# Lane numbers and a triangular mask read from PSUM in an on-chip edge ranking

## The chip, the cores and the metric

The kernel runs on one core of a Trainium2 chip. Its engines run at the same time, each with its own instruction queue: TensorE (PE in the profile; PEld is its weight load), VectorE (DVE), ScalarE (ACT), GpSimd (POOL) and SyncE (SP), which issues transfers. SBUF is the working memory, PSUM the eight banks of 128 x 512 float32 into which TensorE writes. The metric is the device time of one execution in microseconds (us); lower is better.

## The reference

Four graph layers run over one graph of 3125 nodes with 256 features and 100,000 edges. Each layer gathers node rows along the edges, weighs them, sums them by a node of each edge, and ends in a residual sum and a layernorm.

```
edge_index = stack([src, dst])
x = layernorm(x + L0(x, edge_index, edge_weight, ...))       # two graph convolutions, sums by dst
x = layernorm(x + L1(x, edge_attr_8, edge_attr_4, ...))      # edge MLP, sums by src
x = layernorm(x + L2(x, ..., edge_attr_3, edge_index))       # attention, softmax by dst
x = layernorm(x + L3(src, dst, x, ...))                      # degree-normalised sum by src
```

For example, the first layer's sums are these:

```
deg_out = segment_sum(edge_weight, src);  deg_in = segment_sum(edge_weight, dst)
norm = edge_weight * rsqrt(deg_out[src] * deg_in[dst] + 1e-12)
agg = segment_sum((x @ W)[src] * norm[:, None], dst)
```

The sums by segment need the edges in order of their source node for two layers and in order of their target node for the other two. The kernel makes both orders on the chip, and the change lies in that part alone.

## The kernel before, in words

Edges are laid out as 128 lanes of EJ = 784. A node number is called a key, and is split into its low seven bits (`key_lo`, 0 to 127) and the rest (`key_hi`, 0 to 24). Both are kept as bfloat16 in the SBUF buffer `big`. The work goes in batches of BJ = 16 edges a lane, so NBATCH = 49 batches for the source keys (k = 0) and 49 for the target keys (k = 1). In one batch:

- VectorE compares every key with the lane numbers 0 to 127 (`hot_lo`, L516, 16 x 128 results) and 0 to 24 (`hot_hi`, L517, 16 x 25), and multiplies the second with three parts of the edge weight (`hot_w`, L519). The lane numbers are `iota_b`, a bfloat16 row in the SBUF buffer `small`. A broadcast operand repeats the key along a row.
- VectorE then takes sixteen rows of all keys of an edge column (`bcast`, loaded by SyncE), marks the keys equal to the lane's own, masks them with the triangle `lower` (a float32 128 x 128 matrix in the SBUF buffer `wts`), and sums them (L526): so many equal keys stand in earlier lanes. Each of these instructions has a second record that reads its accumulator.
- Two comparisons like the first (`cnt_lo`, `cnt_hi`, L479 and L480) count keys: all 49 batches of the source keys run ahead of the source ranking, and those of the target keys one by one inside it.
- TensorE turns `hot_lo` over (L418, into halves of banks 1 and 7), adds up prefix counts over the batch (L425 and L428, banks 2 and 3), sums degrees (L433, bank 6) and counts (L397, bank 0), and picks each edge's prefix count (L446, `pick_tensor`). The picks of even batches go to bank 4 and those of odd ones to bank 5. ScalarE copies between these steps.
- VectorE multiplies the picks with `hot_hi` and reduces them to a row number for every edge (L535 to L550, `rows_vector`). The last of these instructions, L550, signals `rows_ready`.
- GpSimd issues, for each of the batch's sixteen edge columns, one indirect DMA (a scatter, L307) that writes 128 edge records to their rows in DRAM. All 784 scatters of the source side come before the 784 of the target side.

All queues are in the order in which the code is written. On VectorE a source batch is: rank batch b, count target batch b, make the rows of batch b - 1. On TensorE it is: rank b, count b, pick b. Semaphores hold an instruction until its inputs are there: L516 waits for the picks two batches back, L535 for the picks of its own batch, and a pick, from the third batch on, for the rows made two batches before, since they read the same bank.

When all source scatters have landed, the edge MLP of the second layer runs (`mlp_vector` starts it with L669; TensorE's last part of it, L748, releases VectorE's L675). It stands behind the ranking on VectorE's and TensorE's queues. The kernel goes on to the first layer when the MLP, all scatters and the block numbers are done; all engines meet there.

The logits stage, of which one group of rows below is, belongs to the third layer: GpSimd gathers node rows (L1509) while VectorE multiplies a PSUM bank with rows in SBUF (L1620).

Of the kernel before, what the change touches and what calls it, by code (L numbers as in the profile page):

```python
# [6 lines left out]
F32, I32, BF16 = mybir.dt.float32, mybir.dt.int32, mybir.dt.bfloat16  # L7
ALU, ACT, AX = mybir.AluOpType, mybir.ActivationFunctionType, mybir.AxisListType
# [5 lines left out]
P = 128  # L14
N, E, D = 3125, 100000, 256
NB = -(-N // P)
NPAD = NB * P
LAST = N - (NB - 1) * P
BJ = 16
EJ = up(-(-E // P), BJ)  # L20
# [66 lines left out]
def program(nc, t, out):  # L87
    with ExitStack() as ctx:
        v, a, pe, g, sp = nc.vector, nc.scalar, nc.tensor, nc.gpsimd, nc.sync
# [22 lines left out]
        ps = [ctx.enter_context(nc.psum_tensor(f"bank{i}", [P, 512], F32))[:, :] for i in range(8)]  # L112
# [14 lines left out]
        ident, iota = sb("ident", P), sb("iota", P)  # L127
        lane = sb("lane", 1)
# [10 lines left out]
        wts = sb("wts", 2432)  # L139
        small = sb("small", 800)  # L140
# [13 lines left out]
        def lanes(col, n, k):  # L154
            return col.rearrange("p (n o) -> p n o", o=1).to_broadcast([col.shape[0], n, k])

        def rows(row, n, k):
            return row.rearrange("p (o k) -> p o k", o=1).to_broadcast([row.shape[0], n, k])
# [15 lines left out]
        def then_v(ins):  # L174
            ins.then_inc(v_step.s, 1)
            v_step.over(1)
            v.wait_ge(v_step.s, v_step.n(0))
# [34 lines left out]
        rows_ready, fields_staged = signal("rows_ready"), signal("fields_staged")  # L212
# [14 lines left out]
        key_f = [take(EJ) for _ in range(2)]  # L227
        key_lo = [take(EJ // 2, BF16) for _ in range(2)]
# [33 lines left out]
        assert o + 3 <= ring.shape[1]  # L262
        HT = BJ // 2
        lane_hot = [cut(wts, k * HT * P, HT * P, HT, P) for k in range(2)]
        lower, left = wts[:, 2 * HT * P:2 * HT * P + P], wts[:, 0:EJ]
        ident_b = wts[:, 2 * HT * P + P:2 * HT * P + P + P // 2].bitcast(BF16)
        hot_bank = [ps[bank].bitcast(BF16) for bank in (1, 7)]
        ones, before, before32 = small[:, 0:P], small[:, P:2 * P], small[:, 2 * P:3 * P]
        iota_b = small[:, 3 * P:3 * P + P // 2].bitcast(BF16)
        o = 3 * P + P // 2  # L270
        nodes, start = small[:, o:o + NB], small[:, o + NB:o + 2 * NB]
        o += 2 * NB
# [164 lines left out]
        def pick_tensor(k, b):  # L437

            at_b = k * NBATCH + b
            pe.wait_ge(prefix_kept.s, at_b + 1)  # L440
            if at_b >= 2:
                pe.wait_ge(rows_ready.s, at_b - 1)
            for half in range(2):
                pe.wait_ge(lanes_hot.s, 2 * at_b + half + 1)
                for q in range(half * HT, (half + 1) * HT):
                    ins = pe.matmul(ps[4 + at_b % 2][:, q * NB:(q + 1) * NB], lane_hot[half][:, q - half * HT, :],  # L446
                                    snap[at_b % 2][:, q, :], start=True, stop=True)
                ins.then_inc(picks_done.s, 1)

        def prepare_tensor():  # L450
            for k in range(2):
                pe.wait_ge(keys_ready.s, k + 1)
                for q in range(7):
                    width = min(P, EJ - q * P)
                    ins = pe.transpose(ps[2 + 2 * k + q // 4][0:width, (q % 4) * P:(q % 4 + 1) * P],
                                       key_f[k][:, q * P:q * P + width], ident)
                ins.then_inc(key_turned.s, 1)
            for b in range(NBATCH):
                count_tensor(0, b)
            start_tensor(0)  # L460
            pe.wait_ge(key_kept.s, 2)
            for b in range(NBATCH):
                rank_tensor(0, b)
                count_tensor(1, b)
                pick_tensor(0, b)
            start_tensor(1)
            for b in range(NBATCH):
                rank_tensor(1, b)
                pick_tensor(1, b)
# [5 lines left out]
        def count_vector(k, b):  # L475
            js, at_b = slice(b * BJ, (b + 1) * BJ), k * NBATCH + b
            if at_b >= 2:
                v.wait_ge(counted_used.s, at_b - 1)
            v.tensor_tensor(cnt_lo[at_b % 2], rows(iota_b, BJ, P), lanes(key_lo[k][:, js], BJ, P), ALU.is_equal)  # L479
            v.tensor_tensor(cnt_hi[at_b % 2], rows(iota_b[:, 0:NB], BJ, NB), lanes(key_hi[k][:, js], BJ, NB),  # L480
                            ALU.is_equal).then_inc(counted_hot.s, 1)

        def start_vector(k, unit, ends):
# [28 lines left out]
        def rank_vector(k, b):  # L512
            js, at_b = slice(b * BJ, (b + 1) * BJ), k * NBATCH + b
            if at_b >= 2:
                v.wait_ge(picks_done.s, 2 * (at_b - 1))
            v.tensor_tensor(hot_lo[at_b % 2], rows(iota_b, BJ, P), lanes(key_lo[k][:, js], BJ, P), ALU.is_equal)  # L516
            then_v(v.tensor_tensor(hot_hi[at_b % 2], rows(iota_b[:, 0:NB], BJ, NB), lanes(key_hi[k][:, js], BJ, NB),  # L517
                                   ALU.is_equal))
            v.tensor_tensor(hot_w[at_b % 2], hot_hi[at_b % 2].rearrange("p j (o k) -> p j o k", o=1)  # L519
                            .to_broadcast([P, BJ, 3, NB]),  # L520
                            w_part[:, :, js].rearrange("p s (j o) -> p j s o", o=1).to_broadcast([P, BJ, 3, NB]),
                            ALU.mult).then_inc(ranked_hot.s, 1)
            v.wait_ge(bcast_in.s(at_b, 2), bcast_in.n(at_b, 2))
            for q in range(BJ):
                at_q = (at_b % 2) * BJ + q
                ins = v.scalar_tensor_tensor(out=bcast[at_b % 2][:, q, :], in0=bcast[at_b % 2][:, q, :],  # L526
                                             scalar=key_f[k][:, b * BJ + q:b * BJ + q + 1], in1=lower,
                                             op0=ALU.is_equal, op1=ALU.mult, accum_out=earlier[:, at_q:at_q + 1])
            ins.then_inc(bcast_used.s, 1)

        def rows_vector(k, b, chunks):
            js, at_b = slice(b * BJ, (b + 1) * BJ), k * NBATCH + b
            v.wait_ge(bcast_used.s, at_b + 1)
            v.wait_ge(picks_done.s, 2 * at_b + 2)
            then_v(v.tensor_tensor(picked_rows, hot_hi[at_b % 2],  # L535
                                   ps[4 + at_b % 2][:, 0:BJ * NB].rearrange("p (j k) -> p j k", j=BJ), ALU.mult))
            then_v(v.tensor_reduce(place, picked_rows, AX.X, ALU.add))
            then_v(v.tensor_tensor(place, place, earlier[:, (at_b % 2) * BJ:(at_b % 2 + 1) * BJ], ALU.add))
            then_v(v.tensor_copy(place_i, place))
            v.tensor_scalar(place_j, place_i, P - 1, None, ALU.bitwise_and)  # L540
            then_v(v.tensor_scalar(place_i, place_i, 7, None, ALU.logical_shift_right))
            v.tensor_copy(place_lo, place_j)
            then_v(v.tensor_copy(place_hi, place_i))
            padded = max(0, EF - b * BJ)
            if padded < BJ:
                n = BJ - padded
                then_v(v.tensor_scalar(place[:, 0:n], iota[:, 0:n], float(P * chunks + b * BJ + padded - EF), pad_lane,
                                       ALU.add, ALU.mult))
                then_v(v.tensor_tensor(place_hi[:, padded:BJ], place_hi[:, padded:BJ], place[:, 0:n], ALU.add))
            v.scalar_tensor_tensor(out=row_of[k][:, js], in0=place_lo, scalar=float(chunks), in1=place_hi,  # L550
                                   op0=ALU.mult, op1=ALU.add).then_inc(rows_ready.s, 1)
# [11 lines left out]
        def prepare_vector():  # L563
# [9 lines left out]
            v.wait_ge(made.s, 2)  # L573
            v.tensor_scalar(ident, iota, lane[:, 0:1], None, ALU.is_equal)
            v.tensor_scalar(before, iota, lane[:, 0:1], None, ALU.is_gt)
            v.tensor_scalar(lower, iota, lane[:, 0:1], None, ALU.is_lt)
            v.tensor_scalar(pad_lane, lane, float(P - 1), None, ALU.is_equal)
            v.tensor_scalar(ident_b, iota, lane[:, 0:1], None, ALU.is_equal)
            then_v(v.tensor_copy(iota_b, iota))
            ins = v.tensor_copy(before32, before)  # L580
            then_v(ins)
            for q in range(3):
# [13 lines left out]
            for k in range(2):  # L596
                v.wait_ge(key_turned.s, k + 1)
                for q in range(7):
                    width = min(P, EJ - q * P)
                    ins = v.tensor_copy(turned_key[k][0:width, q * P:(q + 1) * P],  # L600
                                        ps[2 + 2 * k + q // 4][0:width, (q % 4) * P:(q % 4 + 1) * P])
                ins.then_inc(key_kept.s, 1)
            for b in range(NBATCH):
                count_vector(0, b)
# [1338 lines left out]
```

## Time and profile before

| | |
|---|---|
| median of 3 runs | 10299.16 us (10285.93 to 10341.33) |
| profiled execution | 10339.75 us |
| its span, first to last instruction | 10337.7 us |
| PE busy | 7330.4 us (71%) |
| VectorE busy | 6850.3 us (66%) |
| GpSimd busy | 6842.7 us (66%) |
| ScalarE busy | 3628.8 us (35%) |
| mean granted TensorE clock | 0.792 |

The profile is one execution; its own time and its span are 2 us apart. Shares of busy time are means over the whole program, whose layers have different limits, so a stage is read from its own stretch of the trace. The stages that matter here lie in the first quarter: counting the source keys (about 22 to 160 us), ranking the source keys (to about 830), ranking the target keys (to about 1390) and the rest of the scatters (to 2485). A duration in a timeline row is that of one instruction, or of a run of like ones where a count follows. "issue" is time in which an engine waited for nothing that the profile shows.

### The profile page before, as it was taken

How to read it: one execution, taken by the hardware profiler on the slowest of the kernel's cores; microseconds unless marked ns; L12 is line 12 of the kernel's file. 1: busy time of each engine (PE TensorE's matmuls, PEld its weight loads, DVE VectorE, ACT ScalarE, POOL GpSimd, SP SyncE). 2: the span in 40 equal slices, each digit the busy share in tenths (PEclk: the TensorE clock that was granted, in tenths of full speed). 3: DMA queues.
4: the chain of work that ended last, by engine and by line, in shares of the span. 5: the costliest groups of instructions: out<-in, count | busy, mean ns of one | idle time of the engine just before them, and what ended most of it. 6: DMA issues, size and time to landing. Idle time of an engine off the chain costs nothing. (4 is left out here: it accounts for less than half of the span.)

```text
span 10337.7 us, 138240 instructions
## 1 busy us (share of the span) xinstructions
PE 7330.4 (71%) x31552; PEld 4649.3 (45%) x31552; DVE 6850.3 (66%) x22268; ACT 3628.8 (35%) x10969; POOL 6842.7 (66%) x7181
## 2 busy tenths in 40 slices
PE   4778858830555568877677777577777789968886
PEld 3666734420444433333411113455555568843332
DVE  9999930001777755555599996499999987763334
ACT  1112227730222210000377776255555567720000
POOL 2887777775777757776288885077777744437775
PEclk9777769975777776565799998599999999975555
DMA  3222225532333343335255554144444455523334
GB/s 110 83 81 93 102 64 167 168 99 63 101 102 102 102 89 105 105 105 96 88 172 172 172 170 114 34 144 143 143 142 143 141 138 156 155 88 105 105 105 90
DMA packets 803572, 1204.93 MB, mean 117 GB/s; under 512 B 156923, under 2 KB 647139, under 8 KB 789853
## 3 DMA queue, kind: packets, MB, share of 16 engines
q0 software_dynamic: 256768, 581.35, 22.3%
q1 hardware_dynamic: 546013, 614.73, 18.3%
q8 instruction: 288, 4.72, 0.2%
q14 instruction: 503, 4.12, 0.1%
HBM read 930.46 MB, written 265.07 MB: 116 GB/s over the span
## 5 line engine op out<-in xcount | busy, mean ns | idle before, releaser
L307 POOL DMA_INDIRECT rec_s<-acc,big x784 | 1024.2, 1306 | 446.2 <-issue 263.6
L1003 PE MATMUL bank<-big,ring 128*128 128x256 f32 x1760 | 644.1, 543 | 907.4 <-issue 540.6
L1293 PE MATMUL bank<-ring,wts 128*128 128x512 f32 x1664 | 937.9, 648 | 373.6 <-DVE acc L1280 190.7
L1509 POOL DMA_INDIRECT ring<-att_table,rec_d_sb x880 | 836.6, 951 | 543.9 <-DVEq L189 303.4
L924 POOL DMA_INDIRECT big<-x_table,rec_d_sb x880 | 907.9, 1032 | 323.5 <-issue 187.7
L1215 POOL DMA_INDIRECT ring<-y_table,idx_s x832 | 814.7, 979 | 412.5 <-DVEq L189 201.3
L1068 PE MATMUL bank<-ring 128*128 128x256 f32 x1760 | 911.7, 635 | 223.8 <-DMA ring<-h_table,rec_d_sb 179.2
L1041 POOL DMA_INDIRECT ring<-h_table,rec_d_sb x880 | 832.7, 946 | 341.1 <-issue 188.9
L1041 POOL DMA_INDIRECT ring<-scaled_table,idx_s x832 | 786.8, 946 | 354.3 <-issue 199.5
L1875 PE MATMUL bank<-ring 128*128 128x256 f32 x1664 | 882.6, 644 | 185.1 <-DMA ring<-scaled_table,idx_s 78.7
L1003 PEld LDWEIGHTS bank<-big,ring 128*128 128x128 f32 x1760 | 480.2, 284 | 1071.1 <-issue 973.5
L307 POOL DMA_INDIRECT rec_d<-x_res,big x784 | 750.7, 958 | 260.9 <-issue 260.9
L1236 ACT ACTIVATE ring<-ring,big 128x64 f32<-128x64 f32 x2496 | 680.2, 335 | 255.3 <-DVE ring L1258 226.1
L1068 PEld LDWEIGHTS bank<-ring 128*128 128x128 f32 x1760 | 409.0, 282 | 726.2 <-DMA ring<-h_table,rec_d_sb 698.4
L1293 PEld LDWEIGHTS bank<-ring,wts 128*128 128x128 f32 x1664 | 253.0, 191 | 1057.9 <-POOL ring L1207 484.4
L1060 DVE TENSOR_TENSOR acc<-acc,bank 128x256 f32 x880 | 370.5, 421 | 525.1 <-PE bank L1068 488.0
L1875 PEld LDWEIGHTS bank<-ring 128*128 128x128 f32 x1664 | 397.2, 291 | 670.2 <-DVE ring L1857 362.5
L1589 PE MATMUL bank<-big,ring 128*128 x1760 | 579.6, 412 | 70.7 <-DVE ring L1622 66.4
L1711 POOL TENSOR_TENSOR ring<-acc,ring 128x256 f32<-128x256 f32 x440 | 313.9, 732 | 451.0 <-ACT ring L1738 451.0
L1558 ACT ACTIVATE ring<-bank 128x256 f32<-128x256 f32 x880 | 339.0, 385 | 658.0 <-PE bank L1584 547.3
L1584 PE MATMUL bank<-acc,ring 128*128 128x256 f32 x1760 | 559.8, 402 | 0.0
L1500 POOL TENSOR_TENSOR acc<-ring,big 128x256 f32<-128x256 f32 x440 | 349.4, 813 | 240.9 <-DVE big L1641 235.4
(271 smaller groups left out, 17554.8 us busy)
## 6 DMA issues: line engine op xcount, KB each, us to landing
rows_spill<-ring SPq DMA_DIRECT2D x880, 128.0 KB, 1.9
acc<-rows_spill SPq DMA_DIRECT2D x880, 128.0 KB, 2.1
weights_dram<-acc SPq DMA_DIRECT2D x104, 1024.0 KB
ring<-weights_dram SPq DMA_DIRECT2D x832, 128.0 KB, 2.2
ring<-key_dram SPq DMA_DIRECT2D x98, 1024.0 KB
big<-x_table,rec_d_sb POOLq DMA_INDIRECT x880, 2.8
ring<-h_table,rec_d_sb POOLq DMA_INDIRECT x880, 2.8
ring<-att_table,rec_d_sb POOLq DMA_INDIRECT x880, 3.0
```

Source lines behind the costliest of these rows:

```text
L307: g.indirect_dma_start(out=table, out_offset=bass.IndirectOffsetOnAxis(ap=row_of[k][:, j:j + 1], axis=0), in_=stage[:, j, :], in_offset=No ...
L924: g.indirect_dma_start(out=xg[:, c % RG, :], out_offset=None, in_=x_table, in_offset=bass.IndirectOffsetOnAxis(ap=recd3i[:, c, D_IDX:D_IDX ...
L1003: pe.matmul(ps[c % 8][:, 0:D], onehot[:, c % 8, :], xg[:, c % RG, 0:D], start=True, stop=True).then_inc(summed.s, 1)
L1041: g.indirect_dma_start(out=slot[:, c % ring_len, :], out_offset=None, in_=table, in_offset=bass.IndirectOffsetOnAxis(ap=index(c), axis=0)) ...
L1068: pe.matmul(ps[c % 8][:, 0:D], hot4[:, c % 4, :], hg[:, c % R2, :], start=True, stop=True).then_inc(summed.s, 1)
L1215: g.indirect_dma_start(out=yg[:, n % RY, MUL:], out_offset=None, in_=y_table, in_offset=bass.IndirectOffsetOnAxis(ap=idx_s[:, n:n + 1], ax ...
L1236: ins = a.mul(dots[:, c % 2, d * MUL:(d + 1) * MUL], y[:, (1 + d) * MUL:(2 + d) * MUL], recs3[:, c, S_SH + 1 + d:S_SH + 2 + d])
L1293: pe.matmul(ps[6 + u % 2], oh1[c // 4 % 2][:, c % 4, :], mid[:, c % 2, 0:512], start=(c % GS == 0), stop=(c % GS == GS - 1)).then_inc(summ ...
L1509: g.indirect_dma_start(out=ag[:, n % R3, :], out_offset=None, in_=att_table, in_offset=bass.IndirectOffsetOnAxis(ap=recd3i[:, n, D_IDX:D_I ...
L1584: pe.matmul(ps[4 + c % 2][:, 0:D], rec_t2[:, (c // 16) % 2, :], wexp[:, c % 16, :], start=True, stop=True).then_inc(enc_done.s, 1)
L1589: pe.matmul(ps[1 + c % 3][:, 0:TW], oh2_t[:, c % 8, :], big[:, bass.ds(blk.at(c) * TW + h_at, TW)], start=True, stop=True).then_inc(heads_ ...
L1875: pe.matmul(ps[4 + u % 4][:, 0:D], oh4[:, c % 4, :], sg[:, c % R4, :], start=(c % GS == 0), stop=(c % GS == GS - 1)).then_inc(summed.s, 1)
```

## The change

The lane numbers move from SBUF (`iota_b`, bfloat16) to the first 128 columns of PSUM bank 5 (`iota_p`, float32), and the triangle moves from SBUF (`lower`) to the next 128 columns of the same bank (`lower_p`). The four comparisons (L516, L517, L479, L480) and L526 read them there. Their other operands stay where they were. Bank 5 is therefore taken, and all picks go to bank 4: from the second batch on a pick waits until the rows of the batch just before are made. The transposes of the target keys (L455) go to banks 4 and 7 instead of 4 and 5.

```diff
-        lower, left = wts[:, 2 * HT * P:2 * HT * P + P], wts[:, 0:EJ]
+        left = wts[:, 0:EJ]
...
+        key_bank = [[ps[2], ps[3]], [ps[4], ps[7]]]
+        iota_p, lower_p = ps[5][:, 0:P], ps[5][:, P:2 * P]
         ones, before, before32 = small[:, 0:P], small[:, P:2 * P], small[:, 2 * P:3 * P]
-        iota_b = small[:, 3 * P:3 * P + P // 2].bitcast(BF16)
...
             pe.wait_ge(prefix_kept.s, at_b + 1)
-            if at_b >= 2:
-                pe.wait_ge(rows_ready.s, at_b - 1)
+            if at_b >= 1:
+                pe.wait_ge(rows_ready.s, at_b)
...
-                    ins = pe.matmul(ps[4 + at_b % 2][:, q * NB:(q + 1) * NB], lane_hot[half][:, q - half * HT, :],
+                    ins = pe.matmul(ps[4][:, q * NB:(q + 1) * NB], lane_hot[half][:, q - half * HT, :],
...
-            v.tensor_tensor(cnt_lo[at_b % 2], rows(iota_b, BJ, P), lanes(key_lo[k][:, js], BJ, P), ALU.is_equal)
+            v.tensor_tensor(cnt_lo[at_b % 2], rows(iota_p, BJ, P), lanes(key_lo[k][:, js], BJ, P), ALU.is_equal)
...
-            v.tensor_tensor(hot_lo[at_b % 2], rows(iota_b, BJ, P), lanes(key_lo[k][:, js], BJ, P), ALU.is_equal)
+            v.tensor_tensor(hot_lo[at_b % 2], rows(iota_p, BJ, P), lanes(key_lo[k][:, js], BJ, P), ALU.is_equal)
...
-                                             scalar=key_f[k][:, b * BJ + q:b * BJ + q + 1], in1=lower,
+                                             scalar=key_f[k][:, b * BJ + q:b * BJ + q + 1], in1=lower_p,
...
-                                   ps[4 + at_b % 2][:, 0:BJ * NB].rearrange("p (j k) -> p j k", j=BJ), ALU.mult))
+                                   ps[4][:, 0:BJ * NB].rearrange("p (j k) -> p j k", j=BJ), ALU.mult))
...
-            v.tensor_scalar(lower, iota, lane[:, 0:1], None, ALU.is_lt)
...
-            then_v(v.tensor_copy(iota_b, iota))
+            v.tensor_copy(iota_p, iota)
+            then_v(v.tensor_scalar(lower_p, iota, lane[:, 0:1], None, ALU.is_lt))
```

The number and the order of the instructions on every engine stay, but for two constants that VectorE makes in the other order at the start. VectorE's queue at the start of the source ranking, before; `small` holds the lane numbers, `wts` the triangle, `big` the keys:

```order
L516 TENSOR_TENSOR big<-small,big 128x2048
L517 TENSOR_TENSOR big<-small,big 128x400
L519 TENSOR_TENSOR big<-big,rec_d_sb 128x1200
L526 SCALAR_TENSOR_TENSOR ring<-ring,big,wts 128x128 x16
L479 TENSOR_TENSOR big<-small,big 128x2048
```

The same place in the changed kernel, one line further down in the file:

```order
L517 TENSOR_TENSOR big<-bank5,big 128x2048
L518 TENSOR_TENSOR big<-bank5,big 128x400
L520 TENSOR_TENSOR big<-big,rec_d_sb 128x1200
L527 SCALAR_TENSOR_TENSOR ring<-ring,big,bank5 128x128 x16
L480 TENSOR_TENSOR big<-bank5,big 128x2048
```

Nothing has moved; four of the five lines read bank 5 where they read SBUF. On TensorE, the picks of the second batch and the transposes of the third that stand behind them, before:

```order
L446 MATMUL bank5<-big,wts 128x25 [waits lanes_hot,prefix_kept]
L446 MATMUL bank5<-big,wts 128x25 x7
L446 MATMUL bank5<-big,wts 128x25 [waits lanes_hot]
L446 MATMUL bank5<-big,wts 128x25 x7
L418 MATMUL bank1<-wts,big 128x128 [waits lanes_hot,ranked_hot]
```

And in the changed kernel:

```order
L447 MATMUL bank4<-big,wts 128x25 [waits lanes_hot,rows_ready,prefix_kept]
L447 MATMUL bank4<-big,wts 128x25 x7
L447 MATMUL bank4<-big,wts 128x25 [waits lanes_hot]
L447 MATMUL bank4<-big,wts 128x25 x7
L419 MATMUL bank1<-wts,big 128x128 [waits lanes_hot,ranked_hot]
```

The picks write the one bank, and wait for `rows_ready` already in the second batch; from the third on both kernels name that wait, and the changed one waits for one batch more.

## Rows read from the trace of the kernel before

**Rows 1.** Target ranking: us, busy us of PE, PEld, DVE, ACT, POOL; clock.

```profile
830.00:1386.00 556.00, 489.65 (x4070) 402.26 (x4070) 535.32 (x2232) 119.64 (x147) 435.89 (x348) 0.77 0.28 97
```

**Rows 2.** GpSimd's scatters: three stretches grouped, then min/median/max ns and starts.

```profile
L307 POOL DMA_INDIRECT rec_s<-acc,big x368 | 523.1, 1421 | 305.1 <-DVE big L550 182.6 <-issue 122.4
L307 POOL DMA_INDIRECT rec_s<-acc,big x348 | 437.2, 1256 | 120.4 <-issue 120.4
L307 POOL DMA_INDIRECT rec_s<-acc,big x70 | 67.0, 958 | 21.4 <-issue 21.4
...
L307 POOL DMA_INDIRECT rec_s<-acc,big x784: 953/1057/2999, 186.0 to 1472.9; - x196
L307 POOL DMA_INDIRECT rec_d<-x_res,big x784: 952/958/970, 1474.1 to 2484.5; - x196
```

**Rows 3.** Timeline of one batch, VectorE and GpSimd: start us, us, instruction.

```profile
497.69 2.28 DVE L516 TENSOR_TENSOR big<-small,big 128x2048 bf16<-128x2048 bf16 x1
498.55 2.26 POOL L307 DMA_INDIRECT rec_s<-acc,big  x1 [0.31 <-issue]
499.90 0.57 DVE L517 TENSOR_TENSOR big<-small,big 128x400 bf16<-128x400 bf16 x1
500.50 1.41 DVE L519 TENSOR_TENSOR big<-big,rec_d_sb 128x1200 bf16<-128x1200 bf16 x1
501.12 1.62 POOL L307 DMA_INDIRECT rec_s<-acc,big  x1 [0.30 <-issue]
501.82 0.34 DVE L526 SCALAR_TENSOR_TENSOR ring<-ring,big,wts 128x128 f32<-128x128 f32 x1
...
502.10 0.08 DVE L526 DVE_READ_ACCUMULATOR ring<-ring,big,wts 128x1 f32 x1
...
503.04 1.05 POOL L307 DMA_INDIRECT rec_s<-acc,big  x1 [0.30 <-issue]
...
506.19 2.28 DVE L479 TENSOR_TENSOR big<-small,big 128x2048 bf16<-128x2048 bf16 x1
...
507.13 2.18 POOL L307 DMA_INDIRECT rec_s<-acc,big  x1 [0.30 <-issue]
...
508.40 0.57 DVE L480 TENSOR_TENSOR big<-small,big 128x400 bf16<-128x400 bf16 x1
508.88 0.56 DVE L535 TENSOR_TENSOR ring<-big,bank 128x400 f32<-128x400 bf16 x1
```

**Rows 4.** Waits from 1386 to 2500 us: total, times, longest us.

```profile
DVE ring L675 <- PE bank L748: 705.8, 1, 705.8
DVE acc L669 <- DMA rec_s<-acc,big: 82.9, 1, 82.9
```

**Rows 5.** VectorE's groups from 186 to 830 us: busy us, mean ns.

```profile
L517 DVE TENSOR_TENSOR big<-small,big 128x400 bf16<-128x400 bf16 x47 | 26.7, 569 | 0.0
L535 DVE TENSOR_TENSOR ring<-big,bank 128x400 f32<-128x400 bf16 x46 | 26.2, 570 | 0.0
```

**Rows 6.** Timeline of a target batch, TensorE's picks and VectorE.

```profile
1003.96 3.75 PE L446 MATMUL bank<-big,wts 128*128 128x25 f32 x32
...
1004.77 0.20 DVE L550 SCALAR_TENSOR_TENSOR big<-ring 128x16 int32<-128x16 f32 x1
...
1009.15 1.89 PE L418 MATMUL bank<-wts,big 128*128 128x128 bf16 x16 [1.44 <-DVE big L519]
...
1013.38 0.57 DVE L535 TENSOR_TENSOR ring<-big,bank 128x400 f32<-128x400 bf16 x1
...
1014.50 0.74 PE L446 MATMUL bank<-big,wts 128*128 128x25 f32 x5
```

**Rows 7.** GpSimd's gathers in the logits stage, and two timeline rows there.

```profile
L1509 POOL DMA_INDIRECT ring<-att_table,rec_d_sb x880: 942/948/1025, 6694.0 to 8339.4; - x176
...
7000.44 0.95 POOL L1509 DMA_INDIRECT ring<-att_table,rec_d_sb  x1 [0.30 <-issue]
7000.55 0.42 DVE L1620 TENSOR_TENSOR ring<-bank,ring 128x256 f32<-128x256 f32 x1 [0.16 <-DVE ring L1627]
```

More of the change, by code:

```diff
@@ L454, in prepare_tensor @@
                     width = min(P, EJ - q * P)
-                    ins = pe.transpose(ps[2 + 2 * k + q // 4][0:width, (q % 4) * P:(q % 4 + 1) * P],
+                    ins = pe.transpose(key_bank[k][q // 4][0:width, (q % 4) * P:(q % 4 + 1) * P],
                                        key_f[k][:, q * P:q * P + width], ident)
@@ L478, in count_vector @@
                 v.wait_ge(counted_used.s, at_b - 1)
-            v.tensor_tensor(cnt_lo[at_b % 2], rows(iota_b, BJ, P), lanes(key_lo[k][:, js], BJ, P), ALU.is_equal)
-            v.tensor_tensor(cnt_hi[at_b % 2], rows(iota_b[:, 0:NB], BJ, NB), lanes(key_hi[k][:, js], BJ, NB),
+            v.tensor_tensor(cnt_lo[at_b % 2], rows(iota_p, BJ, P), lanes(key_lo[k][:, js], BJ, P), ALU.is_equal)
+            v.tensor_tensor(cnt_hi[at_b % 2], rows(iota_p[:, 0:NB], BJ, NB), lanes(key_hi[k][:, js], BJ, NB),
                             ALU.is_equal).then_inc(counted_hot.s, 1)
@@ L515, in rank_vector @@
                 v.wait_ge(picks_done.s, 2 * (at_b - 1))
-            v.tensor_tensor(hot_lo[at_b % 2], rows(iota_b, BJ, P), lanes(key_lo[k][:, js], BJ, P), ALU.is_equal)
-            then_v(v.tensor_tensor(hot_hi[at_b % 2], rows(iota_b[:, 0:NB], BJ, NB), lanes(key_hi[k][:, js], BJ, NB),
+            v.tensor_tensor(hot_lo[at_b % 2], rows(iota_p, BJ, P), lanes(key_lo[k][:, js], BJ, P), ALU.is_equal)
+            then_v(v.tensor_tensor(hot_hi[at_b % 2], rows(iota_p[:, 0:NB], BJ, NB), lanes(key_hi[k][:, js], BJ, NB),
                                    ALU.is_equal))
@@ L600, in prepare_vector @@
                     ins = v.tensor_copy(turned_key[k][0:width, q * P:(q + 1) * P],
-                                        ps[2 + 2 * k + q // 4][0:width, (q % 4) * P:(q % 4 + 1) * P])
+                                        key_bank[k][q // 4][0:width, (q % 4) * P:(q % 4 + 1) * P])
                 ins.then_inc(key_kept.s, 1)
```

## The prediction

> **What bounds the kernel now.** I read the chain of waits first. It covers only the last layer and says nothing of the edge ranking, so the ranking is read from its own stretch. The busy times of that stretch [rows 1] show VectorE at 535.3 of 556 us while the target ranking runs. It looks like the bound, but it is not. GpSimd's scatters, grouped by stretch [rows 2], are what ends last: GpSimd waits once, 182.6 us until the first source batch has its row numbers, and afterwards every idle piece before a scatter is plain issue (122.4 us over 367 scatters, about 0.3 each). So it is fed ahead of need from 186 us on, and its 2 x 784 scatters run back to back, the source ones from 186.0 to 1472.9 us and the target ones from 1474.1 to 2484.5, while VectorE is through with the ranking by about 1392 us and then waits 82.9 us for the source scatters [rows 4].
>
> The same rows show what a scatter takes. With VectorE idle (1386 to 1474 us) it takes 958 ns, and the median of the 784 target scatters is 958 ns as well. Beside the source ranking it takes 1421 ns and beside the target ranking 1256 ns. The excess is 368 x 0.463 = 170 us and 348 x 0.298 = 104 us, together 274 us on the engine that ends the stage.
>
> The timeline of one batch [rows 3] shows what makes them long. The scatter of 498.55 begins inside L516 and ends at 500.81, 0.34 us after L517 ends (500.47). The scatter of 507.13 begins inside L479 and ends at 509.31, again 0.34 us after L480 ends (508.97). The scatter of 501.12 begins inside L519 and takes 1.62. Those beside the run of L526 take 1.05 (three in this batch, the first at 503.04). So a scatter that meets one of these comparisons stands until it ends, and goes on at once. All five lines that delay it read two tensors from SBUF. In the second case the end at 509.31 falls inside L535 (508.88 to 509.44), which reads one tensor from SBUF and one from PSUM: L535 does not hold the scatter.
>
> **The change, part by part.** Lines are those of the kernel before.
>
> L516, L517, L479, L480 get their first operand from PSUM and keep one from SBUF. For a scatter that is L535's case with the operands the other way round. That order is in the trace too [rows 7]: L1620 reads PSUM first and SBUF second, and the gather of 7000.44 that runs with it from 7000.55 on takes 0.95. In that whole stage none of 880 gathers takes over 1.025 us. I take their stalls as gone.
>
> L526 gets its third operand from PSUM; in0 and the per-lane scalar stay in SBUF. It costs three scatters a batch 0.10 each, so 98 x 0.3 = 29 us. I take it as gone too, by L535; the range keeps 0 to 29.
>
> L519 is untouched: both inputs stay in SBUF, and it holds the scatters for 1.41 us once a batch. In [rows 3] its scatter loses 1.62 - 0.96 = 0.66. In the changed kernel the scatter reaches it at another phase: scatters come every 0.96 + 0.30 = 1.26 us, so one of them always meets the 1.41 us and loses between 0.15 and 1.41 of it, 0.8 in the middle. 98 x 0.8 = 78 us stay (65 at the 0.66 of the row, 98 at 1.0).
>
> Sum on GpSimd: 274 - 78 = 196 us less. The source scatters end near 1278 instead of 1474 us, the target scatters near 2289 instead of 2485.
>
> VectorE's own times. The nearest rows are L517 (128x400, both from SBUF, mean 569 ns) and L535 (128x400, one from PSUM, mean 570 ns) [rows 5]: reading from PSUM costs nothing there. I take zero for all five lines. Below nothing there is no gain to be had: the ranking would end earlier, but no scatter waits for it. For a short instruction with an accumulator, as L526 is, no row reads PSUM. Sixteen of them now take 506.19 - 501.82 = 4.37 us, 0.27 each, because 0.34 of work and 0.08 of accumulator read overlap their neighbours; if nothing overlapped any more, each would take 0.42, 16 x 0.15 = 2.4 us more a batch and 235 us more over 98. The cover for this is the edge MLP, which needs VectorE's ranking done. VectorE waited 82.9 us for the source scatters and then, with some 12 us between, 705.8 us for TensorE's part of the MLP [rows 4]; so it takes 718 us from its start, and ran from about 1475, when the last source scatter (issued at 1472.9) had landed, to 2193. Now the scatters are in before the ranking ends, so it starts at 1475 - 83 = 1392 and ends at 2110, 179 us ahead of the scatters' 2289. With 235 us more it would end at 2345 and the gain shrink to 140 us. That is the poor end of the range.
>
> In the Trainium skill, VectorE: DVE Perf Modes, section on the TRN2 errata, the fixed part of a VectorE instruction is 58 cycles from SBUF and 120 from PSUM, so by an estimate 62 cycles or 65 ns more each. By that rule the 98 comparisons ahead of the first scatter would start it 6 us later and the sum would be 190 us; the two means, 569 and 570, speak against it.
>
> The picks of all batches now go to bank 4, and the pick of a batch waits for the rows of the batch before. In [rows 6] L446 begins at 1003.96, while L550, which ends those rows, ends at 1004.97: the pick moves by 1.01 us. Behind it on TensorE stand the next batch's transposes, L418, at 1009.15, which already stood idle 1.44 us for VectorE's L519; 3.75 us of picks from 1004.97 end at 1008.72, still ahead of it. The next L535, which needs the picks, begins at 1013.38, 4.7 us later. So the wait costs nothing. In the source ranking the batch is longer (count lines between), which leaves more room.
>
> The other edits: the two constants cost a copy and a comparison of 128x128 as before; the key transposes of the target side go to other banks with the same instructions. Zero.
>
> **Time.** The profiled execution took 10339.75 us (span 10337.7), 40.6 above the median 10299.16 of the three runs. 10339.75 - 196 = 10144 in its own terms; from the median, 10299 - 196 = 10103.
>
> **Rivals.**
> First: the stalls stay. One SBUF input may still be enough to hold a scatter when it is the second operand, or the long scatters have another cause. For it: in no row does a 2048-element comparison read PSUM beside a scatter. Against: the two scatter ends at 0.34 us behind L517 and L480, and L1620. Time 10299, or 10270 if L526 alone is freed. The Trainium skill, SBUF — State Buffer, section Who interferes with whom, has both sides: a VectorE instruction with two SBUF inputs contends with GpSimd's reads, but an inference there has tensor_tensor leave descriptor generation alone, because it takes only the read side of the shared ports. By that inference nothing would be won here; the trace shows scatters held by tensor_tensor for over a microsecond.
>
> Second: the single pick bank puts TensorE and VectorE in series. If the whole 3.75 us of picks came on top of each batch, the ranking would end 98 x 3.75 = 367 us later and the MLP at 2477 instead of 2193: 8 us won, 10291. Against it stand the 4.7 us of room.
>
> Third, on the other side: the same place, but the transposes and prefix sums behind the picks slip as well. From L418 at 1009.15 to the next pick at 1014.50 is 5.35 us; 9.1 us a batch, 892 in all, MLP at 3002, 517 us behind today's 2485: 10816. It turns slower from (2485 - 2110) / 98 = 3.8 us a batch on. For it: TensorE is busy 489.7 of 556 us in the target ranking [rows 1], and its queue is in order. Against it: the picks need only rows that were done 8.4 us ahead of their use.
>
> **How the numbers follow.** Forecast 0.89, first rival 0.05, second 0.03, third 0.03. The forecast's gain runs from 140 (L526 slow) or 147 (274 - 98 - 29) to 209 us (274 - 65); with 20 us for the spread of the runs that is 10070 to 10180, which leaves out the rivals and some of the forecast's own edges. A change under 0.5%, 52 us, can't be told from none. Faster 0.89; same 0.08, the first two rivals; slower 0.03.
>
> **What would show it.** Source scatters near 1.06 us in the mean, with one near 1.7 a batch beside L519 and the rest at 0.96; the first target scatter near 1278 us and the last near 2289; VectorE's wait of 82.9 us gone and the MLP's start tied to the ranking's end; the comparisons at 2.28 and 0.57 us and L526 every 0.27 us as before; the picks' start tied to L550. It is wrong if scatters of over 2 us stay, if L526 holds them, or if the transposes of the next batch begin to wait for the picks.

## The result and the profile after

The changed kernel takes 10118.51 us (median of 10 runs, 10091.42 to 10138.25) against 10311.28 us for the kernel before, timed beside it (10 runs): a ratio of 0.9811, 95% interval 0.9792 to 0.9830, or 193 us less. The forecast was 196 us less. The profiled execution took 10079.27 us with a span of 10077.2, which is below every timed run. Its span is 260.5 us shorter than that of the profile before, so the stage is compared by its own rows, not by the spans.

Lines of the changed kernel stand one further down than before (in the experiments none to five): the scatters are L308, the source comparisons L517 and L518, the weighting L520, the masked sums L527. GpSimd's scatters after, first min/median/max ns and first and last start, then busy us, mean ns and idle us:

```profile
L308 POOL DMA_INDIRECT rec_s<-acc,big x784: 952/958/2177, 185.5 to 1248.3; - x196
L308 POOL DMA_INDIRECT rec_d<-x_res,big x784: 952/958/2151, 1249.5 to 2272.1; - x196
```

```profile
L308 POOL DMA_INDIRECT rec_s<-acc,big x784 | 804.7, 1026 | 441.1 <-issue 258.7 <-DVE big L551 182.4
...
L308 POOL DMA_INDIRECT rec_d<-x_res,big x784 | 764.3, 975 | 259.6 <-issue 259.6
```

These answer to [rows 2]. The last target scatter starts at 2272.1 us instead of 2484.5, so 212 us are won in the stage: 206 in the scatters themselves (1774.9 us of them before, 1569.0 after) and 6 in the gaps between them. The last source scatter starts at 1248.3 instead of 1472.9, and the source mean falls from 1306 ns (1421 and 1256 in the two rankings) to 1026. The target mean has risen from 958 to 975, because the target scatters now begin while VectorE still ranks. What is left of the excess is 784 x 0.068 + 784 x 0.017 = 53 + 13 = 66 us of the 274 before.

The other 48 us between the two spans lie outside this stage. A second profile of the changed kernel, taken with the experiments below, has its last scatter at 2271.6 and a span of 10120.7: the stage agrees to 0.5 us, the spans differ by 43. The medians show 193 us, less than the stage's 212; the interval of the ratio is 175 to 214 us and holds both, so it isn't shown whether the rest of the program gave 19 us back.

One source batch after, from the timeline, VectorE and GpSimd (it answers to [rows 3]):

```profile
505.97 2.28 DVE L517 TENSOR_TENSOR big<-bank,big 128x2048 bf16<-128x2048 f32 x1
...
506.78 0.96 POOL L308 DMA_INDIRECT rec_s<-acc,big  x1 [0.30 <-issue]
508.05 0.96 POOL L308 DMA_INDIRECT rec_s<-acc,big  x1 [0.30 <-issue]
508.17 0.57 DVE L518 TENSOR_TENSOR big<-bank,big 128x400 bf16<-128x400 f32 x1
508.77 1.41 DVE L520 TENSOR_TENSOR big<-big,rec_d_sb 128x1200 bf16<-128x1200 bf16 x1
509.31 1.70 POOL L308 DMA_INDIRECT rec_s<-acc,big  x1 [0.31 <-issue]
510.10 0.34 DVE L527 SCALAR_TENSOR_TENSOR ring<-ring,big,bank 128x128 f32<-128x128 f32 x1
...
511.32 0.96 POOL L308 DMA_INDIRECT rec_s<-acc,big  x1 [0.30 <-issue]
```

The scatters of 506.78 and 508.05 run beside L517 and L518 and take 0.96, where the one of 498.55 before took 2.26. The scatter beside L527, at 511.32, takes 0.96 instead of 1.05. Only the one that meets L520 is long, 1.70.

VectorE's groups from 186 to 830 us after (busy us, mean ns, idle us; they answer to [rows 5]):

```profile
L527 DVE SCALAR_TENSOR_TENSOR ring<-ring,big,bank 128x128 f32<-128x128 f32 x752 | 205.4, 343 | 0.0
...
L536 DVE TENSOR_TENSOR ring<-big,bank 128x400 f32<-128x400 bf16 x48 | 27.1, 565 | 3.9 <-PE bank L447 3.9
...
L518 DVE TENSOR_TENSOR big<-bank,big 128x400 bf16<-128x400 f32 x47 | 26.6, 565 | 0.0
```

The 128x400 comparison from PSUM takes 565 ns, before from SBUF 569. The waits around the MLP's start, from 1300 us on (total, times, longest us):

```profile
DVE ring L676 <- PE bank L749: 698.0, 1, 698.0
...
DVE acc L670 <- DVE deg_d L555: 0.4, 1, 0.4
```

The 82.9 us of [rows 4] are gone. The MLP's first instruction on VectorE waits 0.4 us, for VectorE itself.

### The profile page after: what moved, and what is told of

It reads as the page before. It is cut to its first block and busy times, and to the rows that moved or that the text cites. A ratio compares the mean times of both kernels' runs of the same rounds, so it can differ in the third digit from the quotient of the medians.

```text
span 10077.2 us, 138240 instructions
## 1 busy us (share of the span) xinstructions
PE 7310.0 (73%) x31552; PEld 4670.7 (46%) x31552; DVE 6839.0 (68%) x22268; ACT 3626.4 (36%) x10969; POOL 6641.5 (66%) x7181
## 5 line engine op out<-in xcount | busy, mean ns | idle before, releaser
L308 POOL DMA_INDIRECT rec_s<-acc,big x784 | 804.7, 1026 | 441.1 <-issue 258.7
L1069 PE MATMUL bank<-ring 128*128 128x256 f32 x1760 | 906.0, 631 | 230.4 <-DMA ring<-h_table,rec_d_sb 184.9
L1876 PE MATMUL bank<-ring 128*128 128x256 f32 x1664 | 862.1, 632 | 206.2 <-DMA ring<-scaled_table,idx_s 97.3
L308 POOL DMA_INDIRECT rec_d<-x_res,big x784 | 764.3, 975 | 259.6 <-issue 259.6
L447 PE MATMUL bank<-big,wts 128*128 128x25 f32 x3136 | 473.3, 310 | 127.8 <-issue 123.9
```

The lines of the kernel that those rows point to most:

```text
L308: g.indirect_dma_start(out=table, out_offset=bass.IndirectOffsetOnAxis(ap=row_of[k][:, j:j + 1], axis=0), in_=stage[:, j, :], in_offset=No ...
L1069: pe.matmul(ps[c % 8][:, 0:D], hot4[:, c % 4, :], hg[:, c % R2, :], start=True, stop=True).then_inc(summed.s, 1)
L1876: pe.matmul(ps[4 + u % 4][:, 0:D], oh4[:, c % 4, :], sg[:, c % R4, :], start=(c % GS == 0), stop=(c % GS == GS - 1)).then_inc(summed.s, 1)
```

## The experiments

The theory: a scatter stands while a VectorE instruction reads two tensors from SBUF, and is not held when one of them comes from PSUM. Its rivals: the type of the lane numbers (the change also makes them float32), the new banks, and VectorE's time as such. All experiments that read the lane numbers or the triangle from PSUM keep the single pick bank. The kernel before had a median of 10311.59 us beside the first four and 10316.31 beside the others.

| run | median us | ratio to before (95%) | source scatter, mean ns | last target scatter starts at |
|---|---|---|---|---|
| triangle alone | 10303.59 | 0.9984 (0.9966 to 1.0001) | 1303 | 2478.8 |
| lane numbers alone | 10154.17 | 0.9829 (0.9797 to 0.9862) | 1072 | 2307.1 |
| banks alone | 10321.22 | 1.0006 (0.9986 to 1.0027) | 1309 | 2481.7 |
| float32 from SBUF | 10299.12 | 0.9990 (0.9970 to 1.0010) | 1308 | 2486.1 |
| weights through PSUM too | 10054.58 | 0.9729 (0.9701 to 0.9757) | 958 | 2205.1 |
| comparison twice, from PSUM | 10145.67 | 0.9834 (0.9804 to 0.9864) | 1026 | 2279.3 |
| comparison twice, from SBUF | 10198.21 | 0.9872 (0.9834 to 0.9909) | 1107 | 2340.5 |
| the change, beside the last three | 10126.74 | 0.9814 (0.9783 to 0.9844) | 1025 | 2271.6 |

**Triangle alone.** Against the changed kernel:

```diff
-            v.tensor_tensor(hot_lo[at_b % 2], rows(iota_p, BJ, P), lanes(key_lo[k][:, js], BJ, P), ALU.is_equal)
+            v.tensor_tensor(hot_lo[at_b % 2], rows(iota_b, BJ, P), lanes(key_lo[k][:, js], BJ, P), ALU.is_equal)
```

and so in the other three comparisons, with `iota_b` in SBUF as before.

> The triangle is read from PSUM bank 5, the lane numbers from SBUF as before, one pick bank as in the change. Theory (a scatter stands while a VectorE instruction reads two tensors from SBUF): the four comparisons still hold scatters, so most of the 274 us of excess stays; only the 0.10 us of the three scatters a batch beside the masked sums go, 29 us. Source scatters 1.26 to 1.31 us in the mean, time 10 to 45 us under the kernel before (ratio 0.996 to 0.999). Rival (the masked sums are what mattered, or the single bank): most of the 193 us won, ratio near 0.982.

Its scatters (min/median/max ns, first and last start):

```profile
L309 POOL DMA_INDIRECT rec_s<-acc,big x784: 955/962/2920, 186.0 to 1464.6; - x196
L309 POOL DMA_INDIRECT rec_d<-x_res,big x784: 955/962/1033, 1465.9 to 2478.8; - x196
```

```profile
503.96 0.96 POOL L309 DMA_INDIRECT rec_s<-acc,big  x1 [0.30 <-issue]
...
504.51 2.28 DVE L481 TENSOR_TENSOR big<-small,big 128x2048 bf16<-128x2048 bf16 x1
...
505.23 2.40 POOL L309 DMA_INDIRECT rec_s<-acc,big  x1 [0.30 <-issue]
```

The last start is 6 us earlier than before, not 29, and 3 of the 6 go with the banks (below). The run's median time is 8 us lower, just short of the 10 to 45 expected. The median scatter shows that the theory's step itself is there: 962 instead of 1057 ns, so the 0.10 us beside the masked sums are gone. But the scatters that go faster reach the next comparison sooner and stand longer before it: the one of 505.23 above takes 2.40, the one in the same place of [rows 3] 2.18. Summed over the scatters of the trace, what goes beyond 0.958 us falls from 28 us to 1 beside the masked sums and rises from 183 to 208 beside the comparisons. A small stall in front of a larger one is worth little by itself.

**Lane numbers alone.** Against the changed kernel, `in1=lower` from SBUF in the masked sums:

```diff
-                                             scalar=key_f[k][:, b * BJ + q:b * BJ + q + 1], in1=lower_p,
+                                             scalar=key_f[k][:, b * BJ + q:b * BJ + q + 1], in1=lower,
```

> The lane numbers are read from PSUM, the triangle from SBUF as before, one pick bank. Theory: the comparisons hold no scatter any more, the masked sums still cost about three scatters a batch 0.10 us each, so 29 us less is won than by the whole change: source scatters 1.04 to 1.08 us in the mean, time 150 to 185 us under the kernel before (ratio 0.982 to 0.986), no scatter of 2.2 us behind a comparison. Rival (an SBUF second operand is enough to hold a scatter): no gain, ratio 0.997 to 1.003, source scatters near 1.30 us.

```profile
L308 POOL DMA_INDIRECT rec_s<-acc,big x784: 955/962/2138, 185.6 to 1283.9; - x196
L308 POOL DMA_INDIRECT rec_d<-x_res,big x784: 955/962/1827, 1285.2 to 2307.1; - x196
```

The last scatter starts 177 us earlier than before and 35 later than in the changed kernel. One SBUF operand, standing second, does not hold a scatter. The triangle is worth 35 us behind this edit and 3 in front of it (2481.7 with the banks alone, 2478.8 with the triangle too).

**Banks alone.** Against the triangle alone, the triangle in SBUF as well:

```diff
-                                             scalar=key_f[k][:, b * BJ + q:b * BJ + q + 1], in1=lower_p,
+                                             scalar=key_f[k][:, b * BJ + q:b * BJ + q + 1], in1=lower,
```

> Only the banks change: picks of all batches in bank 4, target keys turned in banks 4 and 7; lane numbers and triangle stay in SBUF. Theory: scatters as before, 1.30 us in the mean, 0 us won (ratio 0.998 to 1.002), TensorE's picks start behind the row numbers and run longer after the pause, with no one behind them late. Rival (the other banks or the later picks give the gain): ratio near 0.982. Rival of the other side (the picks cost time that the change hides): ratio over 1.003.

```profile
L309 POOL DMA_INDIRECT rec_s<-acc,big x784: 955/1057/3002, 186.1 to 1469.7; - x196
L309 POOL DMA_INDIRECT rec_d<-x_res,big x784: 955/962/972, 1471.0 to 2481.7; - x196
```

The banks neither win nor cost anything that stands out: 3 us in the stage, and a ratio with 1 in its interval. TensorE's picks from 186 to 830 us (busy us, mean ns, idle us before) are longer here too, 335 ns against 282, so this goes with the one pick bank and the later start that it brings, not with VectorE's reads from PSUM:

```profile
L448 PE MATMUL bank<-big,wts 128*128 128x25 f32 x1499 | 259.2, 335 | 79.2 <-issue 79.2
```

**Float32 from SBUF.** Against the kernel before:

```diff
-            v.tensor_tensor(hot_lo[at_b % 2], rows(iota_b, BJ, P), lanes(key_lo[k][:, js], BJ, P), ALU.is_equal)
+            v.tensor_tensor(hot_lo[at_b % 2], rows(iota, BJ, P), lanes(key_lo[k][:, js], BJ, P), ALU.is_equal)
```

and so in the other three.

> The kernel before, with the lane numbers read as float32 from SBUF in place of bfloat16 from SBUF. The change also made them float32. Theory (the place counts, not the type): nothing changes, scatters 1.30 us in the mean, ratio 0.998 to 1.002, comparisons 2.28 and 0.57 us. Rival (the type counts): the comparisons stop holding scatters, ratio near 0.984.

```profile
L307 POOL DMA_INDIRECT rec_s<-acc,big x784: 952/1058/3004, 186.1 to 1472.4; - x196
L307 POOL DMA_INDIRECT rec_d<-x_res,big x784: 952/958/971, 1473.7 to 2486.1; - x196
```

Median and maximum are those before to within 5 ns, the last start to within 2 us. The type is ruled out: as float32, too, lane numbers in SBUF hold the scatters.

**Comparison twice.** Against the changed kernel, ahead of L517, from PSUM in one run and from SBUF in the other:

```diff
+            if k == 0:
+                then_v(v.tensor_tensor(hot_lo[at_b % 2], rows(iota_p, BJ, P), lanes(key_lo[k][:, js], BJ, P),
+                                       ALU.is_equal))
```

> The changed kernel with the 16 x 128 comparison of each source batch made twice, both times from PSUM, with a wait between: 49 times some 2.35 us more on VectorE, 115 us in all. Theory: no scatter is held by it and VectorE is not on the path, so scatters stay at 1.00 to 1.06 us in the mean and the time within 25 us of the changed kernel (only the phase to the weighting moves), while the ranking ends some 115 us later. Rival (VectorE's time itself paces the stage): some 115 us slower than the changed kernel.

```profile
L308 POOL DMA_INDIRECT rec_s<-acc,big x784: 952/958/2016, 190.2 to 1248.4; - x196
L308 POOL DMA_INDIRECT rec_d<-x_res,big x784: 954/958/2150, 1249.7 to 2279.3; - x196
```

> As the run before, but the added comparison of each source batch reads the lane numbers from SBUF. Theory: each of the 49 holds the scatter that meets it, 1.0 to 2.0 us, so 50 to 100 us slower than the same kernel with the added comparison from PSUM, source scatters 1.08 to 1.17 us in the mean, and scatters of over 1.9 us once a source batch. Rival (the stalls come with VectorE's load, whatever it reads): both runs alike.

```profile
L309 POOL DMA_INDIRECT rec_s<-acc,big x784: 952/958/2815, 190.3 to 1315.7; - x196
L309 POOL DMA_INDIRECT rec_d<-x_res,big x784: 952/958/2151, 1317.0 to 2340.5; - x196
```

The added work lengthens the ranking alike: its last row instruction starts at 1497.3 us in both runs but for 0.1, 112 us later than in the changed kernel beside them (1385.0). It moves the last scatter by 8 us when it reads PSUM (5 of them because the first scatter starts at 190.2 instead of 185.5) and by 69 us when it reads SBUF. The difference, 61 us, is 1.25 us a batch. The timeline of the second run shows both side by side, L519 the added comparison and L521 the one that was there:

```profile
503.64 2.29 DVE L519 TENSOR_TENSOR big<-small,big 128x2048 bf16<-128x2048 bf16 x1
...
504.42 2.33 POOL L309 DMA_INDIRECT rec_s<-acc,big  x1 [0.30 <-issue]
505.96 2.29 DVE L521 TENSOR_TENSOR big<-bank,big 128x2048 bf16<-128x2048 f32 x1
507.06 0.96 POOL L309 DMA_INDIRECT rec_s<-acc,big  x1 [0.30 <-issue]
```

The scatter of 504.42 begins inside L519 and takes 2.33. The next one runs its whole 0.96 inside L521, which differs only in the place of one operand and in its type, and the type has been ruled out above. VectorE's time is ruled out as a cause.

**Weights through PSUM too.** This takes away the last long instruction of a batch with two SBUF tensors. Against the changed kernel:

```diff
+        w_p = [ps[5][:, (2 + k) * P:(2 + k) * P + 3 * BJ].rearrange("p (s j) -> p s j", s=3) for k in range(2)]
...
+            v.tensor_copy(w_p[at_b % 2], w_part[:, :, js])
...
-                            w_part[:, :, js].rearrange("p s (j o) -> p j s o", o=1).to_broadcast([P, BJ, 3, NB]),
+                            w_p[at_b % 2].rearrange("p s (j o) -> p j s o", o=1).to_broadcast([P, BJ, 3, NB]),
```

> The changed kernel, and VectorE also copies each batch's 48 weight parts to PSUM bank 5 (two places in turn), so that the weighting of the one-hots, the last long instruction with two SBUF tensors in a batch, reads one of them from PSUM. Theory (what holds a scatter is two SBUF tensors): the 1.7 to 2.1 us scatters vanish, source scatters 0.96 to 0.97 us in the mean, the last target scatter near 2205 to 2215 us instead of 2272, time 55 to 65 us under the changed kernel (ratio to the kernel before 0.974 to 0.977), though VectorE does 98 copies more. Rival (the rest of the excess has another cause, or VectorE's time counts): 0 to 20 us slower than the changed kernel, ratio 0.981 to 0.984.

```profile
L309 POOL DMA_INDIRECT rec_s<-acc,big x784: 954/958/1137, 185.7 to 1194.1; - x196
L309 POOL DMA_INDIRECT rec_d<-x_res,big x784: 952/958/968, 1195.3 to 2205.1; - x196
```

```profile
500.07 1.40 DVE L522 TENSOR_TENSOR big<-big,bank 128x1200 bf16<-128x1200 bf16 x1
500.54 0.96 POOL L309 DMA_INDIRECT rec_s<-acc,big  x1 [0.30 <-issue]
...
510.77 0.20 DVE L518 CAST bank<-rec_d_sb 128x48 f32<-128x48 bf16 x1
```

The source mean is 958 ns, with VectorE at work or not; the longest of 784 is 1.137 us, the first of all. The scatter of 500.54 runs beside the weighting L522 and takes 0.96. The added copy, L518, costs VectorE 0.20 us a batch, 20 us over 98, and none of it is seen. The last scatter starts 66.5 us earlier than in the change beside it, just the 66 us that were left, and the median is 72 us lower, a little more than the 55 to 65 expected: this kernel is faster than the one before and the changed one.

**The change again.**

> The changed kernel once more, beside the three others on the same chip: 0.979 to 0.983 of the kernel before, last target scatter near 2272 us, source scatters 1.03 us in the mean.

2271.6 us and 1025 ns, as expected.

## Why the prediction was right, and where it missed

- **The bound and the cause.** GpSimd's scatters end the stage, and two SBUF tensors hold them. The added comparisons (61 us apart by an operand's place) and the weights through PSUM (no excess left) show it.
- **The size.** 196 us were forecast and 193 measured, but that they agree so closely is luck: the stage gained 212, the whole 193. The first target scatter was to start near 1278 us and the last near 2289; they start at 1249.5 and 2272.1. The sum laid all 78 us that were to stay on the source scatters. In fact 53 us stay there, and 13 fall on the target scatters, which now begin inside the ranking.
- **The comparisons.** Their stalls are gone: 177 us by the run with the lane numbers alone, 3 of them perhaps by the banks.
- **The reading of one batch.** The prediction put the end of a held scatter 0.34 us behind the short comparison, L517 or L480, that follows a long one. The cases together say otherwise. From the end of the long instruction under way to the end of the scatter it is 500.81 - 499.97 = 0.84 us for L516, 509.31 - 508.47 = 0.84 for L479 and 502.74 - 501.91 = 0.83 for L519 in [rows 3]; 0.83 for L520 in the batch after shown above, 0.84 for L481 in the run with the triangle alone and 0.82 for L519 in the run with the comparison twice from SBUF. So a scatter waits for the end of the one instruction that it meets and then takes 0.83 us whatever follows; a free one takes 0.96, so it meets it some 0.13 us after its start. The whole trace of before bears this out: of its 233 scatters over 1.1 us, all but the very first end 0.83 to 0.85 us behind the instruction met (93 met L516, 93 L519, 46 L479, and one the short L480). The short comparison held neither of the two in [rows 3], and the scatter of 507.13 passing through L535 proved nothing on PSUM, since it had got by at 508.47. The gather beside L1620 is little better: it met VectorE at about 7000.57, when L1620 had run for 0.02 us. Of what was quoted only the maximum of 1.025 us over 880 gathers bore on the question; the forecast's step was right, its evidence thin, and the proof is in the runs. Better evidence stood in the trace before, though for one SBUF tensor without a second from PSUM: 90 scatters met L537, a 0.57 us reduction of a single tensor, and none took over 0.962 us.
- **The masked sums.** The term of 29 us was booked as if it stood by itself. It is worth 3 us alone (6 with the banks) and 35 behind the other edit. Stalls on one queue do not add up here: what one gives back, the next takes.
- **The weighting.** 78 us were to stay, 66 did. The mid value of 0.8 us a batch hid a pattern. From 186 to 540 us, from 540 to 830 and, in the target ranking, from 830 to 1386, the scatters after (busy us, mean ns):

```profile
L308 POOL DMA_INDIRECT rec_s<-acc,big x260 | 269.5, 1036 | 267.5 <-DVE big L551 182.1 <-issue 85.3
```

```profile
L308 POOL DMA_INDIRECT rec_s<-acc,big x222 | 216.1, 973 | 75.1 <-issue 74.8 <-DVE big L551 0.3
```

```profile
L308 POOL DMA_INDIRECT rec_s<-acc,big x304 | 321.1, 1056 | 99.2 <-issue 99.2
L308 POOL DMA_INDIRECT rec_d<-x_res,big x98 | 107.5, 1097 | 29.9 <-issue 29.9
```

  In the first stretch one scatter a batch takes 1.7. In the second there is hardly one: the batch is longer there (13.93 us against 13.39), eleven free scatters of 1.26 us fit it, and a scatter is always on its way when the weighting begins. The timeline of one such batch:

```profile
702.57 1.47 DVE L520 TENSOR_TENSOR big<-big,rec_d_sb 128x1200 bf16<-128x1200 bf16 x1
702.60 0.96 POOL L308 DMA_INDIRECT rec_s<-acc,big  x1 [0.30 <-issue]
703.87 1.01 POOL L308 DMA_INDIRECT rec_s<-acc,big  x1 [0.30 <-issue]
```

  Now L520 takes 1.47 instead of 1.41 and the scatters 0.96 and 1.01: who comes first holds the other. Most of the 66 us, 43, stays in the target ranking, 0.9 a batch. There 20 of the 22 scatters stand that take over 2 us, up to 2.18, all beside L520. The prediction named such scatters as a sign that it would be wrong; yet by its own sum a scatter can lose up to 1.41 us there, and so take 2.37.
- **The picks.** "So the wait costs nothing" held for the time, but two steps under it failed. The picks were to take 3.75 us and end ahead of the next transposes, with more room in the source ranking. TensorE's groups there, before and then after (busy us, mean ns, idle us before):

```profile
L446 PE MATMUL bank<-big,wts 128*128 128x25 f32 x1482 | 188.8, 282 | 0.0
L418 PE MATMUL bank<-wts,big 128*128 128x128 bf16 x752 | 88.7, 312 | 105.7 <-DVE big L519 105.7
```

```profile
L447 PE MATMUL bank<-big,wts 128*128 128x25 f32 x1527 | 255.8, 329 | 73.0 <-issue 73.0
L419 PE MATMUL bank<-wts,big 128*128 128x128 bf16 x752 | 87.9, 308 | 2.4 <-DVE big L520 2.4
```

  The 105.7 us in which the transposes stood ready for VectorE's weighting have shrunk to 2.4: the picks now wait 73.0 us and take 329 ns each instead of 282. The prediction named late transposes as a sign that it would be wrong. The sign came, and the time did not, since VectorE needs a batch's picks only at the end of its next batch: the ranking's last row instruction starts at 1381.5 us, before at 1388.8, and the run with the banks alone has a ratio of 1.0006. In a batch of the source ranking the picks start at the end of L551 and run into the transposes:

```profile
505.88 0.18 DVE L551 SCALAR_TENSOR_TENSOR big<-ring 128x16 int32<-128x16 f32 x1
...
506.16 4.86 PE L447 MATMUL bank<-big,wts 128*128 128x25 f32 x32 [1.76 <-issue]
...
510.84 1.46 PE L419 MATMUL bank<-wts,big 128*128 128x128 bf16 x12
```

- **What is late next.** VectorE's first MLP instruction starts at 1385 and L676 at 2098 us (1392 and 2110 were forecast); the scatters stay last, 174 us behind.
- **VectorE's own times.** Zero was right: 565 ns for 128x400 from PSUM, 343 ns for a masked sum (350 before). The Trainium skill, VectorE: DVE Perf Modes, section on the TRN2 errata, has a fixed part of 58 cycles with an SBUF source and of 120 with a PSUM source, so 62 more by difference; no row here shows them, and the first scatter starts at 185.5 us, before at 186.0, after 98 comparisons from PSUM.
- **The first rival.** The Trainium skill, SBUF — State Buffer, section Who interferes with whom, has a VectorE instruction with at most one SBUF input, outside the 2-port modes, leave GpSimd alone, and one with two SBUF inputs contend with a GpSimd instruction that reads SBUF: the runs agree in both halves (0.96 inside L521, 2.33 behind L519). Its inference that a tensor_tensor leaves descriptor generation alone can't be carried over to these scatters: a tensor_tensor does hold them. Which part of a scatter is held, no run shows.

## What to carry to other kernels

When GpSimd issues indirect DMAs beside VectorE, group their durations by what VectorE runs: a mean that falls to its floor as soon as VectorE is idle is lost time on GpSimd's queue, although no wait shows it. An operand that is read over and over (a row of numbers, a mask) can stand in PSUM, so that VectorE reads one tensor from there and one from SBUF; here that costs VectorE nothing, and even a copy of 0.20 us per batch pays for a 1.4 us instruction. Take all such instructions away, not the smallest first: here a scatter freed from one stood longer at the next.

## What the runs showed of the hardware

The hold works both ways: a scatter waited up to 2.0 us for VectorE (the maximum in [rows 2], 2.999, less 0.958), and a weighting 0.06 us for a scatter. A scatter meets VectorE once, near its start, and is free from there on. That the length of the batch against the 1.26 us of a free scatter decides which of the two waits is read from the two stretches of the source ranking; no run varied it alone.

The picks are slower where they start later (282 and 329 ns each above). In the changed kernel they begin after TensorE had stood 1.76 us. In the stretch of their first 1.4 us, and in one 3 us after their start, the rows by stretch (us, then busy us of PE, PEld, DVE, ACT, POOL, then TensorE's granted clock) are

```profile
506.10:507.50 1.40, 1.34 (x13) 1.37 (x13) 1.40 (x1) 0.00 (x0) 1.10 (x2) 1.00 0.03 6
...
509.00:510.00 1.00, 1.00 (x7) 1.00 (x6) 1.00 (x1) 0.00 (x0) 0.69 (x2) 0.50 0.04 8
```

so they start at 1.00 (2.4 GHz) and end at 0.50 (1.2 GHz). Before, they followed the counting without such a pause, and the last of them still had

```profile
511.40:513.10 1.70, 1.70 (x16) 1.66 (x15) 1.70 (x1) 0.00 (x0) 1.40 (x2) 1.00 0.02 5
```

a clock of 1.00. They took 3.73 us then and 4.86 in the batch above. That the pause is what moves the fall of the clock into the picks is argued from these rows; no run varied the pause alone.
